# Decay rows of two batches on two 64-row tiles of TensorE, in a Mamba scan

**Trace summary.** One profiled execution on the slowest core, in us unless ns is written; L12 is line 12 of the kernel. 1 busy time (PEld: TensorE's weight loads), 2 busy tenths in 40 slices (PEclk: granted clock), 3 DMA queues, 4 the chain that ended last, 5 costly groups with the idle time before them and its releaser, 6 DMA issues. The chain is left out here.

```text
span 5135.1 us, 111450 instructions
## 1 busy us (share of the span) xinstructions
PE 4459.1 (87%) x41980; PEld 3146.7 (61%) x41980; DVE 2818.7 (55%) x4166; ACT 2335.1 (45%) x5018; POOL 1057.4 (21%) x902
## 2 busy tenths in 40 slices
PE   7999967888866799999999997524999999999979
PEld 6777722222225577777777775122878787878865
DVE  2111065666421588888888886521655555555534
ACT  1111013554652477777777775401544444444420
POOL 2110012102000455555555552010000000000000
PEclk9999967998986899999999998757898989898979
DMA  1000011111122100000000002768333333233368
GB/s 51 29 33 16 11 41 54 34 43 45 50 99 109 29 25 25 20 25 25 25 20 25 25 22 108 287 115 221 75 88 77 89 76 89 73 90 77 86 139 235
DMA packets 340428, 359.85 MB, mean 70 GB/s; under 512 B 160048, under 2 KB 287152, under 8 KB 326128
## 3 DMA queue, kind: packets, MB, share of 16 engines
q1 hardware_dynamic: 280592, 232.56, 16.6%
q0 software_dynamic: 12480, 55.32, 4.4%
q10 hardware_dynamic: 47040, 67.12, 3.5%
HBM read 214.84 MB, written 139.98 MB: 69 GB/s over the span
## 5 line engine op out<-in xcount | busy, mean ns | idle before, releaser
L2154 DVE COPY cv_gm<-cv_pf 128x512 f32<-128x512 f32 x1024 | 663.9, 686 | 414.4 <-PE cv_pf L2074 413.9
L2190 ACT ACTIVATE cv_gm<-cv_pf 128x512 f32<-128x512 f32 x1024 | 561.8, 597 | 501.8 <-PE cv_pf L2074 501.5
L2074 PE MATMUL cv_pf<-cv_ph,st_mt 64*128 64x128 f32 x8192 | 613.9, 293 | 40.6 <-issue 40.4
L2074 PEld LDWEIGHTS cv_pf<-cv_ph,st_mt 64*128 64x128 f32 x8192 | 541.1, 202 | 156.3 <-issue 88.4
L2095 PE MATMUL cv_py<-cv_gm,cv_ux 128*32 128x128 f32 x16384 | 607.9, 291 | 17.7 <-issue 16.1
L1460 DVE SCALAR_TENSOR_TENSOR mm_acc<-mm_raw,mm_cw,mm_acc 128x512 f32<-128x512 f32 x576 | 488.3, 883 | 97.3 <-ACT mm_acc L1361 92.5
L2095 PEld LDWEIGHTS cv_py<-cv_gm,cv_ux 128*32 128x32 f32 x16384 | 450.1, 116 | 69.1 <-issue 26.4
L714 ACT ACTIVATE att_e<-att_sc 128x512 f32<-128x512 f32 (+1 forms) x576 | 303.8, 559 | 330.4 <-PE att_sc L601 181.4
L794 DVE TENSOR_REDUCE att_mp<-att_pu 128x1 f32<-128x512 f32 (+2 forms) x576 | 344.6, 640 | 166.4 <-PE att_pu L688 120.8
L2035 POOL DMA_DIRECT2D y_prod<-cv_yp x64 | 56.8, 887 | 1453.1 <-DVE cv_yp L2162 1453.1
L688 PE MATMUL att_pu<-att_ks,att_qs 128*128 128x512 bf16 (+2 forms) x576 | 236.1, 423 | 65.7 <-DVE att_mp L794 55.1
(11 more groups left out here) (263 smaller groups left out, 8088.5 us busy)
## 6 DMA issues: line engine op xcount, KB each, us to landing
y_prod<-cv_yp POOLq DMA_DIRECT2D x64, 512.0 KB, 4.1
cv_yr<-y_prod SPq DMA_DIRECT2D x256, 128.0 KB, 3.2
ln_x<-t SPq DMA_DIRECT2D x16, 1024.0 KB, 4.8
hn<-ln_y ACTq DMA_DIRECT2D x16, 1024.0 KB, 4.8
mm_xin<-hn SPq DMA_DIRECT2D x64, 256.0 KB, 3.1
u<-dft_uo SPq DMA_DIRECT2D x16, 1024.0 KB, 4.6
cv_u<-u SPq DMA_DIRECT2D x128, 128.0 KB, 2.9
z_hat<-cv_zo SPq DMA_DIRECT2D x64, 256.0 KB, 3.5
```

The lines of the kernel that those rows point to most:

```text
L2074: mm = pe.matmul(pf[:, n % 2, r, x * P:(x + 1) * P], mt[rows, par, half, 4 * n + x, :], ph[rows, k, par * P:(par + 1) * P], start=True, st ...
L2154: copy(gm[:, unit % 2, :, e0:e0 + 4], pf[:, n % 2, side].rearrange("p (x n) -> p n x", x=4)).then_inc(ready, 1)
L2190: evicting(act, lambda dst, src: act.activation(dst, src, ACT.Copy), 0)
```

**Old kernel.**

| | us |
|---|---|
| median of 3 runs | 5156.85 (5150.98 to 5222.49) |
| profiled execution, its own time | 5137.72 |
| span of the profile | 5135.1 |
| PE busy in the span | 4459.1 (87%) |
| DVE busy | 2818.7 (55%) |
| ACT busy | 2335.1 (45%) |
| POOL busy | 1057.4 (21%) |
| first and last pick matmul of the scan | 1718.5 and 3137.4 |

**Computes.**

```python
def _ssd(xh, dt, A, Bm, Cm):
    xdt = xh * dt[..., None]
    dA = dt * A
    ...
    Acs = jnp.cumsum(dAc, axis=2)
    Lmat = jnp.exp(_segsum(dAc.transpose(0, 1, 3, 2)))   # exp(Acs[l] - Acs[s]), l >= s
    Y_diag = jnp.einsum('bcln,bcsn,bchls,bcshp->bclhp', Cc, Bc, Lmat, xc)
    decay_st = jnp.exp(Acs[:, :, -1:, :] - Acs)
    states = jnp.einsum('bcln,bclh,bclhp->bchpn', Bc, decay_st, xc)
    ...
    Y_off = jnp.einsum('bcln,bchpn,bclh->bclhp', Cc, prev, jnp.exp(Acs))
    return (Y_diag + Y_off).reshape(b, l, h, p)
h_f = _mamba3(x, fwd_in_proj, ...)
h_b = _mamba3(x[:, ::-1, :], bwd_in_proj, ...)[:, ::-1, :]
```

**Modification.** The constant of one-hot columns is stacked four times instead of twice, so that it fills 128 partitions. For each chunk SyncE copies the chunk's 64 rows of sums by DMA into a tile `rc`, once on partitions 0 to 63 and once on 64 to 127. The matmuls for a pair of batches take the lower and the upper half of partitions in turn, and write banks B and A. Batch 1 is drawn together with batch 0 at the start of the half step, batches 2 and 3 together where they stood; a pair signals once, at its end.

```diff
-            "c_pick": np.tile(np.eye(2 * B * NH, dtype=np.float32), (2, 1)),
+            "c_pick": np.tile(np.eye(2 * B * NH, dtype=np.float32), (4, 1)),
...
-    PER = dict(xin=16, xc=2, ..., lmm=4, lexp=16, ...
+    PER = dict(xin=16, rin=32, xc=2, ..., lmm=2, lexp=16, ...
...
-        pick_in = s.sb("pick_in", [4 * B * NH, 2 * B * NH])
-        pick = s.sb("pick", [4 * B * NH, 2 * B * NH], F32R)
+        pick_in = s.sb("pick_in", [P, 2 * B * NH])
+        pick = s.sb("pick", [P, 2 * B * NH], F32R)
...
+            t["rc"] = s.sb(f"rc{d}", [P, CH], F32R)
...
                         sp.dma_start(t["xin"][:], hv[:, :, chunk(it, d), :]).then_inc(t["sig"]["xin"].sem, 16)
+                        t["sig"]["lmm"].before(sp, it, 2)
+                        hold(sp, passed_sp)
+                        for side in range(2):
+                            sp.dma_start(t["rc"][HALF * side:HALF * (side + 1)].bitcast(F32),
+                                         st["rows"][:, bass.ds(it * CH, CH)].bitcast(F32)).then_inc(t["sig"]["rin"].sem, 16)
...
-                def decay(it, d, t, S, b):
-
-                    if b < 2:
-                        S["evac"].now(pe, it, (2, 4)[b])
-                    else:
-                        S["lexp"].now(pe, it, NH * (b - 1))
-                    bank = t["BA"[b % 2]]
-                    pe.matmul(bank[:], identb[:], cmb[:], start=True, stop=False, skip_group_check=True)
+                def decay(it, d, t, S, pair):
+
+                    S["rin"].now(pe, it, 32)
+                    for side in range(2):
+                        if pair == 0:
+                            S["evac"].now(pe, it, (2, 4)[side])
+                        else:
+                            S["lexp"].now(pe, it, NH * (side + 1))
+                        pe.matmul(t["BA"[side]][:], identb[:], cmb[:], start=True, stop=False, skip_group_check=True)
                     for h in range(NH):
-                        n = b * NH + h
-                        n += d * B * NH
-                        mm = pe.matmul(bank[:, h * P:(h + 1) * P], pick[:, n:n + 1].broadcast_to((4 * B * NH, P)),
-                                       st["rows"][:, bass.ds(it * CH, CH)] if not isinstance(it, int) else
-                                       st["rows"][:, it * CH:(it + 1) * CH], start=False, stop=(h == NH - 1), skip_group_check=True)
+                        for side in range(2):
+                            n = d * B * NH + (2 * pair + side) * NH + h
+                            rows = slice(HALF * side, HALF * (side + 1))
+                            mm = pe.matmul(t["BA"[side]][:, h * P:(h + 1) * P], pick[rows, n:n + 1].broadcast_to((HALF, P)),
+                                           t["rc"][rows], start=False, stop=(h == NH - 1),
+                                           skip_group_check=True)
                     mm.then_inc(S["lmm"].sem, 1)
...
                         run(from_chunk, back, 0)
                         run(from_chunk, back, 1)
-                    if front:
-                        run(decay, front, 1)
                     if back:
                         run(states, back, 0)
                         run(states, back, 1)
                     if front:
                         run(gate, front, 1)
-                        run(decay, front, 2)
-                        run(decay, front, 3)
+                        run(decay, front, 1)
...
                 def decays(it, d, t, S, b):
-                    S["lmm"].now(act, it, b + 1)
+                    S["lmm"].now(act, it, b // 2 + 1)
```

More of the change, by code:

```diff
@@ L1002, in mamba_scan @@
     H2 = B // 2
-    PER = dict(xin=16, xc=2, halo=1, proj=3, evac=6, zmm=2, thz=2, zs=2, lmm=4, lexp=16, taps=9, th=3, silu=4,
+    PER = dict(xin=16, rin=32, xc=2, halo=1, proj=3, evac=6, zmm=2, thz=2, zs=2, lmm=2, lexp=16, taps=9, th=3, silu=4,
                gmm=1, w=4, xtmm=2, btmm=1, bt=1, xd=2, xdd=2, yomm=2, ydmm=2, y=2, yadd=2, gate=2, stmm=2, stmp=1,
@@ L1007, in mamba_scan @@
                 tensor="proj zmm lmm gmm xtmm btmm yomm ydmm stmm ytmm omm", gpsimd="xc halo xdd gate stmp rs1 rs",
-                sync="xin")
+                sync="xin rin")
     with s.stack:
```

**Outcome.** Change in run time: -1.0%.

| | before | after |
|---|---|---|
| median, us | 5153.91 (4 runs) | 5105.77 (5098.23 to 5122.97, 4 runs) |
| ratio to before | | 0.9895, 95% interval 0.9859 to 0.9931 |
| span of the profile, us | 5135.1 | 5107.3 |
| first to last pick matmul, us | 1718.5 to 3137.4 = 1418.9 | 1722.4 to 3096.7 = 1374.3 |
| one half step in the steady part, us | 22.35 | 21.66 |

The change is worth about 1%, 36 to 73 us by the interval. The two traces place 44.6 us of it between the first and the last pick of the scan (1418.9 - 1374.3), and 64 x (22.35 - 21.66) = 44 us says the same. The two profiled spans differ by 27.8 us only, because the single execution after was 3.9 us later at the first pick and 12.9 us longer behind the scan.

The account below looks back on a forecast made before the run. The prediction took TensorE to set the pace in the scan. Pairs on two tiles save 70 us, a new wait gives back 22, so 48 us less: 5108 us, range 5070 to 5150.

Parts of the forecast that it names:

- TensorE was said to bound the scan: In the scan, TensorE sets the pace, busy 1354.9 of 1380 us at full clock; time taken from its in-order stream shortens the scan.
- Two pairs were said to save: Draws in the scan: each pair takes 1.2 to 1.3 us, 0.55 less; two pairs in 64 half steps make 70 us.
- the price of a pick on one tile: Decay batches in the scan: eight picks hold 1.18 us, about 147 ns each; on two tiles about 0.6 us.
- The convolution's 74 ns for a pick: Convolution, already alternating two 64-row tiles: 1856 same-shape matmuls take 136.5 us, 74 ns each, taken to show tiles overlap.
- The late signal of the second pair: Second pair signals only at its end: about 0.35 us new wait for ScalarE's exponentials, 64 times, gives back 22 us.
- The earlier demand for the second bank: First pair in the scan wants the second bank's eviction earlier than before; counted as nothing.
- The copies of rows: Two small copies per chunk have more than a half step to land and cost nothing.
- The way to the other side: Picks on two tiles writing all 128 output partitions would not overlap: 70 us gone, later signal and earlier eviction stay, about 5185 us.
- The wait of 22 us: Second x transposes in the scan: about 0.35 us of new wait, 64 times, gives back 22 us.
- The sum of 48 us: Whole kernel: 70 us saved by the pairs less 22 us of wait is 48 us; outside the scan nothing changes.

**Why the prediction was right.**

The main cause of the gain is that matmuls on the two 64-row tiles run at once on an engine that set the pace. With all picks of a pair on one tile, and all else as in the change, the scan's half step was 22.54 us instead of 21.66, and the kernel took 5165 us, level with the one before (ratio 1.0014); the second tile alone is worth 0.88 us in each of 64 half steps, 56 us. Drawing two batches in one block saves another 0.39 us, and a new wait for ScalarE takes 0.58 us back.

- TensorE was said to bound the scan, 1354.9 of 1380 us busy at full clock. Right: of 1.27 us taken from it, all arrived but the 0.58 us of the new wait, and the half step went from 22.35 to 21.66 us. Where that wait was filled with transposes of B, the half step went on to 21.42 us.
- Two pairs were said to save 2 x 0.55 = 1.10 us per half step, by the overlap of picks alone. The starts show 0.57 for the first and 0.70 for the second, 1.27 in all, but only 0.88 of it is overlap. The step taken too simply was the price of a pick on one tile, 147 ns, which was to be halved. It was 0.11 us of pick in a row, and the remainder was the changes between 128-row and 64-row matmuls (the first pick 0.16 us, the last 0.20 before a 128-row matmul). The overlap halves the 0.11 only: two picks, one on each tile, take 0.11 us together, which gives 0.88 us for sixteen. The other 0.39 us come from putting picks in one block, so that fewer changes are made, and from masks in a row, the first of which takes 0.22 us where it took 0.32. The prediction counted nothing for either, so that its overlap term was too large and a term was missing. That the total came close is in part luck.
- The convolution's 74 ns for a pick was a busy time at a granted clock of 0.91, with the edges of each block in it: in the trace before, a block of 16 takes 1.02 us from its start to the next matmul (3702.72 to 3703.74), the same 0.16 and 0.20 at the edges and 0.11 for each pair between. In a row a pick costs 56 ns there and here.
- The late signal of the second pair was said to give back 0.35 us in a wait of the second x transposes. The mechanism was right, its size too small: with its effect on the following matmul it is 0.58. From the end of the pair ScalarE needs 0.22 us to begin and another 2.22 us until the transposes start, 2.44 in all, while TensorE has 1.91 us of work, so it waits 0.53 us. The estimate counted 2.17 for the exponentials and too little for the 0.22 ahead of them and the 0.05 behind. The signal is not all of the wait. From the start of the second pair's draw, ScalarE begins after 1.34 us instead of 1.12, only 0.22 later; the rest is that TensorE reaches the transposes 0.70 us sooner, while before it came only 0.40 us after ScalarE would have let it start. With only the first two batches drawn as a pair this wait did not exist, and the half step was 21.79 us: the second pair brings 0.70 and gives back 0.57.
- The earlier demand for the second bank was counted at nothing, and no wait for it shows in the steady half steps. The copies of rows were counted at nothing: with the copies alone, and the draws one by one as before, the half step stayed at 22.35 us.
- The way to the other side was that picks writing the same 128 output partitions would not overlap, with about 5185 us. They do overlap. The kernel with all picks on one tile shows what that case would have been: 5165 us, and a half step 0.19 us longer than before, since the grouping pays for most of the wait. The wait of 22 us alone would give 5157 + 22 = 5179 us; nothing measured stands for the other 6.

The sum of 48 us compares with 44 us in the scan. The saving was too small by 0.17 and the wait by 0.23 us per half step, and these errors cancelled; that is luck too. The kernel's own median fell by 48 us, with an interval of 36 to 73 us that can't tell the two sums apart.

**What to carry to other kernels.**

Short matmuls with a contraction of 64 rows or fewer, on an engine that sets the pace, are worth spreading over both 64-row tiles, each into its own bank: here the pair took 0.11 us instead of 0.22. Put them in one block: each excursion from 128-row to 64-row matmuls and back cost about 0.14 us at its picks (0.05 at the first, 0.09 at the last) and about 0.09 us more at the end of the mask ahead of them. That also holds for work moved into a gap. Before joining two signals into one, add up who reads the second half of the pair, and how much that engine has in hand: of what the second pair saved, four fifths went into a wait for ScalarE.

**What the runs showed of the hardware.**

- A pick with a stationary of 64x128 and 128 columns took 0.11 us in a row on one tile, and 0.056 us each when it alternated between two tiles, both at full granted clock. That is the full factor of two that the Trainium skill, TensorEngine Tiling (Array Packing), Theoretical Speedup, puts as the limit for a dimension up to 64.
- A change from 128-row to 64-row matmuls cost about 0.05 us at the first pick and about 0.09 us at the 128-row matmul ahead of it (a mask took 0.31 us before a pick and 0.22 before another mask; four x transposes took 0.53 us before 64-row transposes and 0.44 before 128-row ones). The way back cost about 0.09 us. The two edges at the picks made up a quarter of the apparent price of a pick.
- Code behind the scan that was the same in both kernels differed in granted clock there: 0.90 from 3600 to 4900 us in the execution of the kernel before that took 5137.72 us, 0.86 in the execution of the same kernel with only the copies of rows added, which took 5186.87 us, though their scans differ by 0.9 us. In a kernel of this length a change of 40 us in one stage is read from that stage's own first and last instruction.
